# 64x64 score tiles with keys masked on ScalarE, and expert weights applied ahead of the down projection

**Profile.** One profiled execution on the slowest core, in us unless ns is written; L12 is line 12 of the kernel. 1 busy time (PEld: TensorE's weight loads), 2 busy tenths in 40 slices (PEclk: granted clock), 3 DMA queues, 4 the chain that ended last, 5 costly groups with the idle time before them and its releaser, 6 DMA issues.

```text
span 87.4 us, 2019 instructions; the slowest of 8 cores (85.4 to 87.4 us)
## 1 busy us (share of the span) xinstructions
PE 75.0 (86%) x662; PEld 56.0 (64%) x662; DVE 69.7 (80%) x224; ACT 59.5 (68%) x158; POOL 49.2 (56%) x75
## 2 busy tenths in 40 slices
PE   4963999999989689678989699988999999999930
PEld 3722956656645476533555467657899998999720
DVE  3029757795989997999999889972699999998970
ACT  2422475489899668593759848889979984778500
POOL 7346999960207949646992896052497269500230
PEclk9997557999999999999999999999999999999997
DMA  0899980000000000000000000000000000011002
GB/s 10 265 198 282 319 253 6 0 0 8 0 4 4 0 0 8 0 0 4 0 0 0 0 8 0 0 0 8 0 0 0 4 4 8 0 31 29 0 0 60
DMA packets 4346, 3.30 MB, mean 38 GB/s; under 512 B 616, under 2 KB 4080, under 8 KB 4336
## 3 DMA queue, kind: packets, MB, share of 16 engines
q1 hardware_dynamic: 4048, 3.04, 12.3%
q10 hardware_dynamic: 288, 0.13, 0.6%
HBM read 2.91 MB, written 0.26 MB: 36 GB/s over the span
## 4 chain that ended last, share of the span: by engine, by line
PE 46%; DVE 26%; POOL 8%; issue 6%; DMA 5%; ACT 4%; POOLq 1%; DVEq 0%; ACTq 0%
PE score_bank L411 10%; PE score_bank L774 7%; DMA x_all<-in_x 5%; DVE xn L185 4%; DVE neg_max L415 4%; DVE shifted L423 4%; PE e_bank L317 3%; PE c_bank L730 3%; POOL attend_rstd L181 3%; DVE xf L185 2%; PE e_bank L730 2%; DVE k_act L570 2%; PE c_bank L732 2%; PE e_bank L731 2%; PE c_bank L731 2%
## 5 line engine op out<-in xcount | busy, mean ns | idle before, releaser
L411 PE MATMUL score_bank<-k_bd,q_stat 128*128 128x512 f32 x32 | 18.3, 655 | 0.3 <-DVE shifted L423 0.3
L308 POOL TENSOR_TENSOR k_bd<-k_swap,first_sb 128x512 f32<-128x512 f32 x15 | 15.4, 1048 | 2.4 <-ACT k_swap L297 2.4
L415 DVE TENSOR_REDUCE neg_max<-score_bank 128x8 f32<-128x512 f32 x16 | 10.9, 683 | 2.4 <-PE score_bank L411 2.2
L431 ACT ACTIVATE probs<-shifted 128x512 f32<-128x512 f32 x16 | 9.9, 631 | 2.1 <-DVE shifted L423 2.0
L423 DVE TENSOR_TENSOR shifted<-score_bank,neg_max 128x512 f32<-128x512 f32 x16 | 11.0, 685 | 0.3
L439 PE MATMUL turn_bank<-ident,probs 128*128 128x128 f32 x64 | 9.7, 278 | 0.5 <-ACT probs L431 0.2
L439 PEld LDWEIGHTS turn_bank<-ident,probs 128*128 128x128 f32 x64 | 7.2, 141 | 3.7 <-ACT probs L431 2.3
L447 ACT COPY probs_t<-turn_bank 128x512 f32<-128x512 f32 x16 | 9.0, 592 | 0.8 <-PE turn_bank L439 0.8
L774 PE MATMUL score_bank<-w_down,act_e 128*128 128x128 f32 x64 | 9.1, 277 | 0.4 <-DVE x_all L815 0.3
L774 PEld LDWEIGHTS score_bank<-w_down,act_e 128*128 128x128 f32 x64 | 8.0, 191 | 0.7 <-issue 0.7
L185 DVE TENSOR_SCALAR xn<-x_all,attend_moments,attend_rstd 128x128 f32<-128x128 f32 x8 | 6.0, 756 | 2.1 <-POOL attend_rstd L181 2.0
(11 more groups left out here) (161 smaller groups left out, 206.4 us busy)
## 6 DMA issues: line engine op xcount, KB each, us to landing
w_gate_up<-in_gate_up SPq DMA_DIRECT2D x1, 1024.0 KB, 8.6
w_down<-in_down SPq DMA_DIRECT2D x1, 512.0 KB, 7.4
w_sq<-in_squares SPq DMA_DIRECT2D x1, 448.0 KB, 6.4
ctx_sb<-in_ctx_t SPq DMA_DIRECT2D x1, 256.0 KB, 3.9
out<-x_all SPq DMA_DIRECT2D x2, 128.0 KB, 1.8
first_sb<-in_first SPq DMA_DIRECT2D x1, 196.0 KB, 4.0
x_all<-in_x SPq DMA_DIRECT2D x1, 192.0 KB, 4.9
x_all<-in_x ACTq DMA_DIRECT2D x1, 64.0 KB, 4.2
```

The costliest lines, as they stand in the source:

```text
L308: engine.tensor_tensor(k_bd[i][:, s], k_swap[l][:, t, s, :].unsqueeze(1).to_broadcast([P, HALF, SEQ]), mask.unsqueeze(2).to_broadcast([P, ...
L411: pe.matmul(score_banks[s][:], q_stat[i % 2][:, 2 * s:2 * s + 2, :], k_bd[i][:, s], start=True, stop=True).then_inc(scores_ready, 1)
L415: dve.tensor_reduce(neg_max[:, i, s * HALF:(s + 1) * HALF], score_banks[s][:].rearrange("p (h k) -> p h k", k=SEQ), AX.X, ALU.max, negate= ...
L431: act.activation(probs[i % 2][:, s], shifted[i % 2][:, s], ACT.Exp, scale=SCALE).then_inc(probs_ready, 1)
```

**Old kernel.**

| what | before |
|---|---|
| time, median of 3 runs (lowest to highest) | 88.96 us (88.82 to 89.38) |
| the profiled execution: its own time | 89.14 us |
| span of its slowest core; of all 8 cores | 87.4 us; 85.4 to 87.4 us |
| busy, of the span: PE, DVE, ACT, POOL | 75.0, 69.7, 59.5, 49.2 us |
| `find_max` and `shift` on DVE, 16 each | 683 and 685 ns each |
| exponential and `copy_probs` on ACT, 16 each | 631 and 592 ns each |
| normalising `xn` on DVE (L185), 8 | 756 ns each in the mean |
| `act_unit` and `clip_unit` on DVE, 16 each | 416 and 300 ns each |
| one gate and up matmul, 128x256, at full clock | 0.12 us in the chain |
| `side` addition on POOL, 128x256, 4 | 728 ns each |

**Task.**

```python
x = x + L0_xattn(layernorm(x), ctx)          # q, k, v without bias, no output projection
x = x + L0_ffn(layernorm(x))                 # sigmoid(xr @ W_r.T) * (relu(xk @ W_k.T)**2 @ W_v.T)
x = x + L1_xattn(layernorm(x), ctx)          # with bq, bk, bv and Wo, bo
x = x + L1_ffn(layernorm(x))

def xattn(q, k, v):                          # 64 sequences of 64 tokens, 16 heads of 8
    logits = einsum('bhqd,bhkd->bhqk', q, k) / sqrt(8)
    return einsum('bhqk,bhkd->bhqd', softmax(logits), v)

def L1_ffn(flat):                            # 8 experts, the best 2 of each token
    scores = softmax(flat @ router_weight.T + router_bias)
    topk_vals, topk_idx = top_k(scores, 2)
    w = zeros((T, E)).at[arange(T)[:, None], topk_idx].set(topk_vals)
    gu = einsum('th,ehf->tef', flat, gate_up_proj) + gate_up_bias
    gate = minimum(gu[..., :I], 7.0)
    up = clip(gu[..., I:], -7.0, 7.0)
    act = (up + 1.0) * gate * sigmoid(1.702 * gate)
    down = einsum('tei,eih->teh', act, down_proj) + down_bias
    return einsum('teh,te->th', down, w)
```

**Patch.** The scores of a run become four matmuls of 64 rows, 64 query columns and 512 key columns each, and `score_banks` are two pairs. The shifted scores are turned by PE before the exponential, into the bank that they came from, and ACT writes the exponential straight to `probs_t`. For the second layer's keys ACT applies the head mask while it evacuates PSUM, all tiles at once for one head; POOL builds keys for tiles 1 to 3 of the first layer, DVE those of tile 0. `square_mix` goes from DVE to ACT. In the expert layer PE spreads each expert's token weights over the partitions (`spread_weights`), DVE multiplies silu by them, POOL clips the up half, and the down projections of a half, with the bias rows, accumulate in one PSUM bank that is added to `x_all` once. The weights and bias rows for that are split into two float32r parts. All five engine lists are reordered; this is the core of the diff:

```diff
-GU_PARTS = 4
-SLOTS = 6
-SIDE_EXPERTS = (0, 3)
-SIDE_UNITS = [u for u in range(UNITS) if u % EXPERTS in SIDE_EXPERTS]
-MAIN_UNITS = [u for u in range(UNITS) if u % EXPERTS not in SIDE_EXPERTS]
-SIDE_PER_HALF, MAIN_PER_HALF = len(SIDE_UNITS) // HALVES, len(MAIN_UNITS) // HALVES
+GU_PARTS = 8
+SLOTS = 10
+WEIGHT_PAIRS = UNITS // 2
...
+        def build_first_keys(dve):
+            dve.wait_ge(first_loaded, 16)
+            dve.wait_ge(k_ready, 1)
+            first = o_bank[:, 0:P].rearrange("p (b k) -> p b k", b=2)
+            for b in (0, 1):
+                dve.tensor_tensor(k_bd[0][:, b], first[:, b].unsqueeze(1).to_broadcast([P, HALF, SEQ]), mask_by_key, ALU.mult).then_inc(k_first_built, 1)
+        def copy_keys(act):
+            act.wait_ge(k_ready, 2)
+            act.copy(keys[:], d_bank[:, 0:(TILES - 1) * P].rearrange("p (t b k) -> p t b k", b=2, k=SEQ)).then_inc(k_copied, 1)
+        def build_keys(pool, t, b):
+            pool.wait_ge(first_loaded, 16)
+            pool.wait_ge(k_copied, 1)
+            pool.tensor_tensor(k_bd[t][:, b], keys[:, t - 1, b].unsqueeze(1).to_broadcast([P, HALF, SEQ]), mask_by_key, ALU.mult).then_inc(k_built, 1)
...
+        def build_second_keys(act, h):
+            act.wait_ge(k_ready, 3)
+            act.wait_ge(bk_masked, 1)
+            act.activation(k_second[:, :, :, h, :], d_bank[:].rearrange("p (t b k) -> p t b k", b=2, k=SEQ), ACT.Identity,
+                           bias=masked_bk[:, h:h + 1], scale=mask[:, h:h + 1]).then_inc(k_second_built, 1)
...
-        def scores(pe, i, s):
-            if s == 0:
-                pe.wait_ge(q_copied, i + 1)
-                if i == 0:
-                    pe.wait_ge(k_first_built, 2)
-                else:
-                    pe.wait_ge(k_built, 2 * i)
-            if i:
-                pe.wait_ge(shifted_ready, 2 * (i - 1) + s + 1)
-            pe.matmul(score_banks[s][:], q_stat[i % 2][:, 2 * s:2 * s + 2, :], k_bd[i][:, s], start=True, stop=True).then_inc(scores_ready, 1)
...
+        def scores(pe, i):
+            l, t = RUN_AT[i]
+            pe.wait_ge(q_copied, i + 1)
+            if i == 0:
+                pe.wait_ge(k_first_built, 2)
+            elif l == 0:
+                pe.wait_ge(k_built, 2 * t)
+            elif t == 0:
+                pe.wait_ge(k_second_built, HALF)
+            if i >= 2:
+                pe.wait_ge(probs_ready, 2 * (i - 1))
+            for b in (0, 1):
+                tokens = slice(SEQ * b, SEQ * (b + 1))
+                for s in (0, 1):
+                    rows = slice(SEQ * s, SEQ * (s + 1))
+                    pe.matmul(score_banks[i % 2][s][tokens, :], q_t[i % 2][rows, tokens],
+                              k_bd[i][rows, b], start=True, stop=True).then_inc(scores_ready, 1)
+        by_score = lambda ap: ap.rearrange("p (h k) -> p h k", k=SEQ)
         def find_max(dve, i, s):
...
+        def turn_shifted(pe, i, s):
+            pe.wait_ge(shifted_ready, 2 * i + s + 1)
+            for n in range(PAIRS):
+                mm = pe.transpose(score_banks[i % 2][s][:, n * P:(n + 1) * P], shifted[i % 2][:, s, n * P:(n + 1) * P], ident[:])
+            mm.then_inc(shifted_turned, 1)
         def exponentiate(act, i, s):
-            act.wait_ge(shifted_ready, 2 * i + s + 1)
+            act.wait_ge(shifted_turned, 2 * i + s + 1)
             if i >= 2:
-                act.wait_ge(probs_turned, 2 * (i - 2) + s + 1)
-            act.activation(probs[i % 2][:, s], shifted[i % 2][:, s], ACT.Exp, scale=SCALE).then_inc(probs_ready, 1)
-        def turn_probs(pe, i, s):
...
-        def copy_probs(act, i, s):
...
                 act.wait_ge(mixed_ready, i - 1)
-            act.copy(probs_t[i % 2][:, s * PAIRS:(s + 1) * PAIRS, :],
-                     turn_banks[s][:].rearrange("p (n t) -> p n t", t=P)).then_inc(turned_copied, 1)
+            act.activation(probs_t[i % 2][:, s * PAIRS:(s + 1) * PAIRS, :],
+                           score_banks[i % 2][s][:].rearrange("p (n t) -> p n t", t=P), ACT.Exp, scale=SCALE).then_inc(probs_ready, 1)
         def mix_values(pe, i):
...
-        def square_mix(dve, t):
-            dve.wait_ge(relu_done, t + 1)
-            dve.tensor_tensor(k_act[t][:], relu_k[t][:], relu_k[t][:], ALU.mult).then_inc(k_act_ready, 1)
+        def square_mix(act, t):
+            act.wait_ge(relu_done, t + 1)
+            act.activation(k_act[t][:], relu_k[t][:], ACT.Square).then_inc(k_act_ready, 1)
...
+            dve.tensor_copy(w_split[g][:, :, 0, :].bitcast(F32R), w_tok[g][:]).then_inc(chain[g], 1)
+            dve.wait_ge(chain[g], 11)
+            dve.tensor_tensor(w_split[g][:, :, 1, :], w_tok[g][:], w_split[g][:, :, 0, :], ALU.subtract).then_inc(chain[g], 1)
...
+        def spread_weights(pe, n):
+            g, first = divmod(2 * n, EXPERTS)
+            pe.wait_ge(w_copied, g + 1)
+            if n == 0:
+                pe.wait_ge(select_ready, 1)
+                pe.wait_ge(probs_ready, 2 * RUNS)
+            if n >= 2:
+                pe.wait_ge(weighed, 2 * (n - 1))
+            for k in (0, 1):
+                mm = pe.matmul(SPREAD_BANKS[n % 2][:, k * HT:(k + 1) * HT],
+                               select[:, first + k:first + k + 1].to_broadcast([2 * EXPERTS, P]), w_tok_t[g][:], start=True, stop=True)
+            mm.then_inc(w_spread, 1)
+        def start_sums(pe, g):
             pe.wait_ge(w_copied, g + 1)
             if g == 0:
                 pe.wait_ge(attn_ready, RUNS)
-                pe.wait_ge(biases_ready, 3)
+                pe.wait_ge(down_bias_ready, 3)
             else:
-                pe.wait_ge(side_started, g)
+                pe.wait_ge(attended[1], TILES)
             for j in range(HALF_TILES):
-                mm = pe.matmul(o_bank[:, j * P:(j + 1) * P], w_tok_t[g][:, j * P:(j + 1) * P], bias_alpha[:], start=True, stop=True)
-            mm.then_inc(w_biased, 1)
-        def start_side(act, g):
-            act.wait_ge(w_biased, g + 1)
-            act.copy(side[g][:], o_bank[:, 0:HT]).then_inc(side_started, 1)
+                tokens = slice(j * P, (j + 1) * P)
+                pe.matmul(SUM_BANKS[g][:, tokens], w_tok_t[g][:, tokens], bias_hi[:], start=(j == 0), stop=False)
+                pe.matmul(SUM_BANKS[g][:, tokens], w_tok_t[g][:, tokens], bias_lo[:], start=False, stop=False)
         def gate_up_unit(pe, u):
...
-        def clip_unit(dve, u):
+        def clip_unit(pool, u):
             k = u % SLOTS
-            dve.wait_ge(up_copied, u + 1)
-            dve.tensor_scalar(up_one[k][:], up_one[k][:], LIMIT + 1.0, 1.0 - LIMIT, ALU.min, ALU.max).then_inc(clipped, 1)
+            pool.wait_ge(up_copied, u + 1)
+            pool.tensor_scalar(up_one[k][:], up_one[k][:], LIMIT + 1.0, 1.0 - LIMIT, ALU.min, ALU.max).then_inc(clipped, 1)
+        def weigh_unit(dve, u):
+            k, n = u % SLOTS, u // 2
+            dve.wait_ge(silu_done, u + 1)
+            dve.wait_ge(w_spread, n + 1)
+            dve.scalar_tensor_tensor(silu[k][:], silu[k][:], SILU_LIMIT, SPREAD_BANKS[n % 2][:, (u % 2) * HT:(u % 2 + 1) * HT],
+                                     ALU.min, ALU.mult).then_inc(weighed, 1)
         def act_unit(dve, u):
             k = u % SLOTS
-            dve.wait_ge(silu_done, u + 1)
+            dve.wait_ge(weighed, u + 1)
             dve.wait_ge(clipped, u + 1)
             if u >= SLOTS:
                 dve.wait_ge(down_done, u - SLOTS + 1)
-            dve.scalar_tensor_tensor(act_e[k][:], silu[k][:], SILU_LIMIT, up_one[k][:], ALU.min, ALU.mult).then_inc(act_ready, 1)
+            dve.tensor_tensor(act_e[k][:], silu[k][:], up_one[k][:], ALU.mult).then_inc(act_ready, 1)
         def down_unit(pe, u):
-            e, k = u % EXPERTS, u % SLOTS
+            g, e = divmod(u, EXPERTS)
+            k, last = u % SLOTS, e == EXPERTS - 1
             pe.wait_ge(act_ready, u + 1)
             if u == 0:
                 pe.wait_ge(down_loaded, 16)
-            if u < 2:
-                pe.wait_ge(shifted_ready, 2 * RUNS)
-            elif u - 2 in SIDE_UNITS:
-                pe.wait_ge(weighed, SIDE_UNITS.index(u - 2) + 1)
-            else:
-                pe.wait_ge(accumulated, HALF_TILES * (MAIN_UNITS.index(u - 2) + 1))
             for j in range(HALF_TILES):
-                mm = pe.matmul(score_banks[u % 2][:, j * P:(j + 1) * P], act_e[k][:, j * P:(j + 1) * P], w_down[:, e, :], start=True, stop=True)
+                tokens = slice(j * P, (j + 1) * P)
+                mm = pe.matmul(SUM_BANKS[g][:, tokens], act_e[k][:, tokens], w_down[:, e, :], start=False, stop=last and j == HALF_TILES - 1)
             mm.then_inc(down_done, 1)
-        def weigh_unit(act, u):
-            g, e = divmod(u, EXPERTS)
-            n = SIDE_UNITS.index(u)
-            act.wait_ge(down_done, u + 1)
-            if n % SIDE_PER_HALF == 0:
-                act.wait_ge(chain[g], LINKS)
-            if n >= 2:
-                act.wait_ge(side_summed, n - 1)
-            for j in range(HALF_TILES):
```

(153 more changed lines are left out.)

545 lines of the change are left out of this document (233 added, 312 removed).

**Predicted.** PE was taken to bound attention's start, DVE the middle, both the expert layer. 88.96 us less 2.5 (scores), 2 (middle) and 2 (expert end) gave about 82.5 us, with clip loss 82.9 us; range 79 to 87 us.

**Outcome.** The edit saved 4.8% of the run time.

The changed kernel took 84.81 us (median of 5 runs, 84.44 to 85.86), the kernel before 89.12 us beside it (88.82 to 89.46): ratio 0.9519, 95% interval 0.948 to 0.9557, about 4.3 us less. The forecast was 82.9 us, range 79 to 87. A disturbed run can be a few per cent longer, so ratios here use undisturbed runs alone.

A forecast was written before the change was run, and what follows sets the result against it.

The forecast's parts named there:

- If four quarters also overlap: Attention scores: if four quarter matmuls share the array, a run needs about 0.86 us instead of 1.72 us of PE.
- Only the first layer turns that into time, about 2.5 us: Attention: of near 7 us PE saved on scores, only the first layer, where PE limits, shortens the kernel, about 2.5 us.
- 2 us in the middle: Middle, DVE the limit: squarings and POOL's second-layer key builds go, normalising shortens, probability copy's hop goes; 2 us of span.
- The end of the expert layer leaves 2 us less: Expert layer's end: 3.7 us from bias sum to last addition; a single addition after the last down matmul saves about 2 us.
- DVE's 6 us of relief: Expert layer: DVE loses 24 weighings, 8.2 us, and 16 clips, 4.8 us, gains 16 multiplications, 6.7 us; 6 us net.
- POOL's clips, some loss: Expert layer: clips on POOL at 0.4 to 0.7 us each cost some time, moving the forecast from 82.5 to 82.9 us.

**Why the prediction was nearly right, and where its steps missed.**

**The main cause.** The kernel became 4.3 us faster because the scores of a run take about 1.05 us of TensorE in four quarter tiles instead of two whole-array matmuls of 0.86 us. With everything of the change kept but the scores made by two whole-array matmuls, the kernel took 89.35 us, 0.9997 of the kernel before: the whole gain gone, in lists laid out for the quarters. The rest of the change sums to nothing: the other changes of attention gained about 2 us and the new expert layer cost as much. With the quarters put into the kernel before, all four in one place behind both shifts of the run before, it took 96.57 us, because scores and shifts then waited for each other by turns and the granted clock fell. So the quarters did not pay there; which of the second pair of score banks and the new order makes them pay in the changed kernel, no run separates.

**"If four quarters also overlap" (right).** The prediction took it from 32 value matmuls that finished in 0.58 us. They are 16 matmuls of 64 columns with two records each; at the whole-array matmul's 0.86 us for 512 columns they would take 1.7 us one after another, by estimate, so the reading holds. Four quarters of 512 columns took 1.02 to 1.14 us on the chain against 0.86 us for a single whole-array matmul, so they overlap, though not to the 0.86 us that was forecast. The Trainium skill, TensorEngine Tiling (Array Packing), Key Properties, says that different tiles can execute their weight loads and matmuls in parallel; the trace agrees, by these 1.02 to 1.14 us.

**"Only the first layer turns that into time, about 2.5 us" (wrong).** The first layer gave what was said, and the second layer, put at nothing, gave as much: by the starts of the score matmuls the lead over the variant with whole-array scores was 2.4 us at the fifth run, the first of the second layer, and 4.4 us at the eighth. The step took "DVE is busy 9.72 of 10 us" of the profile before as DVE being the limit after. The same change took work off DVE (on core 0, at full clock, 9.43 of 10 us before and 8.12 after in that stretch), and the chain went from 46% to 65% through PE. That DVE's relief is what let the saving through in the second layer is argued from this; no run puts the work back on DVE there. A shared limit has to be read again once the other half of the change has acted.

**"2 us in the middle" (the size fits, its parts were not isolated).** Attention of the change with the old expert layer took 82.58 us, 6.2 us under the kernel before by its ratio of 0.9301; the quarters' 4.3 us leaves 1.9 us, if the two add up. With whole-array scores in the changed kernel the first gate and up matmul still started 2.6 us earlier than in the kernel before (56.32 against 58.95 us), which fits. One part was seen: normalising `xn` fell from a mean of 756 ns to 430 ns. Before, the first one started at 6.42 us beside a key build on POOL at 6.38 us and took 1.08 us; afterwards no key build ran there and it took 0.35 us. The Trainium skill, SBUF — State Buffer, Terms, says that DVE and GpSimd lock a port pair for a whole instruction and the loser blocks. The trace agrees that one waited for the other, as the slow one ended 0.08 us after the key build did; 1.08 us is less, though, than the 1.00 us that the build still ran and 0.35 us together. What the shorter way through ScalarE was worth stays open: putting the exponential back ahead of the turn, with a copy behind it, gave 99.13 us, but TensorE stood 11.2 us waiting for the exponentials in an order laid out without that step.

**"The end of the expert layer leaves 2 us less" (wrong, the step that missed most).** The new expert layer costs time: with the old one behind the same attention the kernel was 1.9 us faster than with the new one (ratio 0.9301 against 0.9519). Two terms were off. The end was booked at 2 us of the 3.7 us from the bias sum to the last addition, but in most of that time TensorE still worked on the last down projections: its last matmul ended at 83.96 us, 0.9 us ahead of the end at 84.85 us, after a wait of 0.35 us. The new end leaves 0.45 us behind the last matmul and no such wait, so it gained 0.8 us. The spreading matmuls, which weigh the experts ahead of the down projection, were forecast at 16 times 0.12 us, 1.9 us, from the gate and up matmuls, and then not charged to the sum, although the prediction had said that PE was full there. They held 3.6% of the chain, 3.0 us, 0.15 to 0.22 us each. With six of their eight pairs left out, cores at full clock ended after 78.8 us instead of 81.0 us, 2.2 us less. By its own figures the prediction should have had this stage about even; the measured ones, 0.8 us less and 3.0 us more, account for the loss. DVE's 6 us of relief brought no gain on balance, since PE was the limit, but part of it was needed, as the clips show.

**"POOL's clips, some loss" (wrong in sign).** With the clips back on DVE, each right ahead of its multiplication, the kernel took 86.74 us, 2.2 us more: at the end DVE becomes the releaser of the final projections, whose matmuls waited 1.1 us and whose weight loads 1.9 us for it.

That the total came within 2 us of the forecast is in part luck, as two misses had opposite signs: 2 us too little from the quarters, 4 us too much from the expert layer.

**What to carry to other kernels.**

Where TensorE and VectorE are both near full, first name what the change takes off each of them, then ask which is the limit afterwards: a saving on one can count once the other is relieved. A tail is worth only what lies behind the fullest engine's last instruction, here 0.9 us of 3.7 us. Work that moves from VectorE to TensorE to shorten a tail is paid nearly in full if TensorE has no free time, so charge every new matmul to the sum. Before faster matmuls are joined in one place, look at what their PSUM banks wait for: with one pair of banks the joined quarters made this kernel 7.7 us slower, with two pairs and another order they were worth 4.3 us.

**What the runs showed of the hardware.**

Cores that ran alike up to 44 us can part by the granted clock alone. In the changed kernel core 5 and core 0, from 42 us in steps of 2 us:

```profile
42.00:44.00 2.00, 1.24 (x10) 0.62 (x7) 1.73 (x8) 0.64 (x2) 0.40 (x2) 1.00 0.00 0
44.00:46.00 2.00, 1.77 (x9) 1.47 (x10) 1.93 (x6) 0.62 (x2) 1.03 (x2) 0.77 0.00 0
46.00:48.00 2.00, 2.00 (x11) 0.39 (x9) 1.05 (x3) 1.22 (x4) 0.91 (x3) 0.50 0.00 0
```

```profile
42.00:44.00 2.00, 1.25 (x10) 0.63 (x7) 1.73 (x8) 0.64 (x2) 0.39 (x2) 1.00 0.00 0
44.00:46.00 2.00, 1.76 (x14) 1.30 (x18) 1.93 (x6) 0.65 (x3) 1.05 (x2) 1.00 0.00 0
46.00:48.00 2.00, 1.79 (x13) 0.63 (x12) 1.65 (x5) 1.37 (x6) 1.47 (x4) 1.00 0.00 0
```

After the same 1.24 us of work in 2 us, core 5 was granted 1.2 GHz (0.50) and core 0 kept 2.4 GHz. Core 5 ended 1.4 us later (82.4 against 81.0 us), and core 2 likewise (clock 0.979 on both). The metric is the slowest core, so such a fall of the clock costs this much as soon as one core is caught; that the little work from 42 to 44 us is the whole reason is not shown, as core 0 had done the same and kept its clock.

A float32r matmul of 256 columns mostly took 0.12 us on the chain with 128 rows (gate and up) and 0.15 to 0.22 us with 16 rows (spreading). No run tells whether the rows, the repeated weight column or the change of shape makes the difference.
